# Cross-attention mask added on TensorE as -1e9, second gates moved into the scans, in an eight-core transformer kernel

**Profiler page.** The page is one execution under the profiler, slowest core; times in us unless marked ns, Lnnn a source line. Parts: engine busy times, 40 slices in busy tenths (PEclk is TensorE's granted clock), DMA queues, the critical chain, the costliest instruction groups (busy, mean ns, idle before and its releaser), DMA issues.

```text
span 195.6 us, 2792 instructions; the slowest of 8 cores (191.3 to 195.6 us)
## 1 busy us (share of the span) xinstructions
PE 164.2 (84%) x905; PEld 97.2 (50%) x905; DVE 138.9 (71%) x290; ACT 108.3 (55%) x282; POOL 78.7 (40%) x77
## 2 busy tenths in 40 slices
PE   7689475799798659999785988789989999789992
PEld 2268351235454425554442944256456796345940
DVE  4757999999999999976797249766972006346445
ACT  3149996955976448897658077104826440139200
POOL 1117236749977665673532019702342000018010
PEclk9979889699999996999999699789999999999999
DMA  5899950000000000021003000000000000000000
GB/s 79 224 325 336 313 205 3 2 0 8 16 16 15 12 0 3 0 65 44 0 2 96 15 0 0 3 0 0 2 0 3 0 0 3 0 0 3 0 0 15
DMA packets 6894, 8.85 MB, mean 45 GB/s; under 512 B 2912, under 2 KB 5728, under 8 KB 6624
## 3 DMA queue, kind: packets, MB, share of 16 engines
q1 hardware_dynamic: 6880, 8.68, 15.2%
HBM read 7.24 MB, written 0.07 MB: 37 GB/s over the span
## 4 chain that ended last, share of the span: by engine, by line
PE 36%; DVE 21%; issue 18%; ACT 13%; POOL 8%; DMA 2%; POOLq 0%; DVEq 0%; SPq 0%; ACTq 0%
PE ps L1417 34%; DVE hst L746 6%; POOL hc L504 3%; ACT ps L1174 3%; DMA x_res<-x 2%; ACT att L1316 2%; DVE xn L610 1%; PE ps L1425 1%; ACT hst L1304 1%; DVE relu_u L880 1%; DVE att L372 1%; POOL rstd L417 1%; POOL att L355 1%; DVE dbu L756 1%; DVE hc L975 1%
## 5 line engine op out<-in xcount | busy, mean ns | idle before, releaser
L504 POOL TENSOR_TENSOR hc<-hst,cbc 128x1024 f32<-128x1024 f32 x14 | 33.0, 2360 | 18.4 <-DVE hst L746 18.4
L1417 PE MATMUL ps<-hc,w_first 128*128 128x512 f32 x64 | 33.5, 652 | 2.6 <-POOL hc L504 2.6
L1174 ACT ACTIVATE ps<-delta,acol 128x256 f32<-128x256 f32 x64 | 27.2, 472 | 7.0 <-DVE hst L746 6.9
L417 POOL TENSOR_TENSOR rstd<-veps,mhalf 128x2 f32<-128x2 f32 x10 | 7.1, 713 | 56.8 <-DVE veps L605 56.8
L746 DVE TENSOR_TENSOR_SCAN hst<-ps,hst,dbu 128x512 f32<-128x512 f32 x16 | 20.2, 1275 | 1.1 <-ACT ps L1174 1.1
L731 DVE TENSOR_TENSOR dbu<-du,ps 128x1024 f32<-128x1024 f32 x16 | 19.4, 1218 | 1.4
L746 DVE TENSOR_TENSOR_SCAN hst<-ps,dbu 128x512 f32<-128x512 f32 x16 | 19.1, 1212 | 0.0
L1417 PE MATMUL ps<-parts 128*128 128x512 bf16 x63 | 17.7, 419 | 1.2 <-DVE parts L618 1.2
L1417 PEld LDWEIGHTS ps<-hc,w_first 128*128 128x128 f32 x64 | 11.7, 200 | 13.9 <-issue 9.3
L1417 PE MATMUL ps<-parts,pickb 128*128 128x256 bf16 x64 | 11.0, 281 | 7.6 <-ACT cbc L1187 7.5
L1417 PEld LDWEIGHTS ps<-parts,pickb 128*128 128x128 bf16 x64 | 5.8, 102 | 14.1 <-ACT cbc L1187 9.5
(11 more groups left out here) (229 smaller groups left out, 350.7 us busy)
## 6 DMA issues: line engine op xcount, KB each, us to landing
w_soft<-pack_soft SPq DMA_DIRECT2D x1, 2060.0 KB, 16.7
w_xatt<-pack_xatt SPq DMA_DIRECT2D x1, 1041.0 KB, 11.9
q_slots<-qparts SPq DMA_DIRECT2D x16, 64.0 KB, 2.6
w_linatt<-pack_linatt SPq DMA_DIRECT2D x1, 897.0 KB, 19.5
w_moe<-pack_moe SPq DMA_DIRECT2D x1, 588.0 KB, 18.0
w_moe<-pack_moe SPq DMA_DIRECT2D x1, 580.0 KB, 19.7
w_mixer<-pack_mixer SPq DMA_DIRECT2D x1, 552.0 KB, 7.8
w_inner<-pack_inner SPq DMA_DIRECT2D x1, 512.0 KB, 6.0
```

The lines of the kernel that those rows point to most:

```text
L417: nc.gpsimd.tensor_tensor(rstd[:, b, :], veps[:, b, :], mhalf[:, :], ALU.pow).then_inc(s["rstd_ready"], 1)
L504: nc.gpsimd.tensor_tensor(hc[:, p % 2], hst[:, 2 * i:2 * i + 2], cbc[:, p % 2].rearrange("p k (o t) -> p k o t", o=1) .to_broadcast([P, 2, ...
L1174: ins = a.activation(ps[:, DA_BANK[k], dh * S + dh:(dh + 1) * S], delta[:, b, dh, dh:S], ACT.Exp, scale=acol[:, dh, n:n + 1])
L1417: return nc.tensor.matmul(out, lhsT, rhs, start=start, stop=stop, **kw)
```

**Old kernel.**

| | us |
|---|---|
| median of 3 runs | 198.52 (198.01 to 198.94) |
| the profiled execution's own time | 197.34 |
| its span on the slowest core | 195.6 (cores 191.3 to 195.6) |
| PE, DVE, ACT, POOL busy | 164.2, 138.9, 108.3, 78.7 |

**Reference program.**

```python
# L0 attn: selective scan, gated
delta = softplus(dt_raw @ W_dt.T + b_dt)
h = exp(delta * A) * h + delta * B_ssm * x_conv        # over 512 steps, 256 channels x 16 states
y = (einsum(h, C_ssm) + x_conv * D) * silu(z)
out = y @ W_out.T
# L0 xattn: 16 heads of 8
scores = einsum('bhqd,bhkd->bhqk', q, k) * SCALE
scores = where(mask == 0, -1e9, scores)
attn = silu(scores)                                    # no softmax: a masked weight is 0
out = einsum('bhqk,bhkd->bhqd', attn, v)
```

**Patch.** GpSimd turns the integer mask into -1e9 or 0 in bf16 (two instructions among block 1's scans, in place of one in the prologue), and a matmul by a bf16 identity writes it into each score bank, onto which the scores are then summed; SiLU gives the masked weights directly. All 24 mask multiplications go. The gates of block 1 are multiplied on TensorE in pair 9, copied by ScalarE, and get their SiLU behind the scans. GpSimd's row masking of `xc` is split in two and stands first, with its input loaded earlier. Edge additions come after the second scan of a pair instead of the first. Five weight-preparation units move one pair forward and one query copy one pair back. After the scans, GpSimd's fills and VectorE's output copies and first expert sums take other places.

```diff
@@ SOFT_AT
-SOFT_AT = (5, 6, 7, 8, 11, 12, 13, 14, 15)
+SOFT_AT = (5, 6, 7, 8, 10, 11, 12, 13, 14)
@@ sync
+                if pk == "inner":
+                    sp.dma_start(valid[:, :], valid_d).then_inc(s["ld_valid"], 16)
                 if pk == "mixer":
-                    sp.dma_start(valid[:, :], valid_d).then_inc(s["ld_valid"], 16)
@@ gpsimd
             def masked_rows(b):
...
+                for dh in range(DH):
+                    pool.wait_ge(s["xc_ready"], DH * b + dh + 1)
+                    ins = nc.gpsimd.tensor_tensor(
+                        xcm[:, b, dh].rearrange("p (t c) -> p t c", c=P), xc[:, b, dh].rearrange("p (t c) -> p t c", c=P),
+                        valid[:, b * TT:(b + 1) * TT].rearrange("p (t u) -> p t u", u=1).to_broadcast([P, TT, P]),
+                        ALU.mult)
-            pool.wait_ge(s["ld_mask"], 32)
-            nc.gpsimd.tensor_scalar(keep[:, :, :, :], mask_i[:, :, :, :], 0.0, 0.0, ALU.is_equal,
-                                    ALU.is_equal).then_inc(s["keep_ready"], 1)
+            def mask_terms(b):
+                pool.wait_ge(s["ld_mask"], 32)
+                nc.gpsimd.tensor_scalar(masked[:, :, b, :], mask_i[:, :, b, :], 0.0, MASKED_SCORE, ALU.is_equal,
+                                        ALU.mult).then_inc(s["masked_ready"], 1)
...
+                if p == PAIRS + 1:
+                    mask_terms(0)
+                if p == PAIRS + 3:
+                    mask_terms(1)
...
-            mask_unit(0, 1, pool, nc.gpsimd)
             norm(1, 1)
-            for g in range(1, G):
-                mask_unit(g, 1, pool, nc.gpsimd)
-            norm(2, 0)
-            for g in range(G):
-                mask_unit(G + g, 1, pool, nc.gpsimd)
             nc.gpsimd.memset(tails[:, :, :, KR:32], 0.0).then_inc(s["pads_zeroed"], 1)
             nc.gpsimd.memset(vaug[:, :, :, :], 0.0).then_inc(s["zeroed"], 1)
             pool.wait_ge(s["zeroed"], 2)
             nc.gpsimd.memset(vaug[:, :, :, HD:HD + 1], 1.0).then_inc(s["zeroed"], 1)
+            norm(2, 0)
@@ vector
             v.tensor_copy(pickb[:, :], m["pick"])
+            v.tensor_copy(identb[:, :], ident).then_inc(s["identb_ready"], 1)
...
                 scan(p, 0)
-                if PAIRS <= p + 1 < NB * PAIRS:
-                    add_edges(p + 1)
...
                 scan(p, 1)
+                if PAIRS <= p + 1 < NB * PAIRS:
+                    add_edges(p + 1)
...
-            mask_unit(0, 0, dve, v)
             mixed(1)
             moments(1, 1)
-            mask_unit(0, 2, dve, v)
             scaled(1, 1)
-            mask_weights(1)
-            mask_weights(2)
             outputs(0, 0)
             split_queries(1)
-            mask_weights(3)
             outputs(0, 1)
...
             choose(2, 0)
-            mask_weights(G)
-            mask_weights(G + 1)
-            for g in range(2, G):
-                mask_weights(G + g)
-                outputs(1, g - 2)
-            outputs(1, G - 2)
-            outputs(1, G - 1)
             weigh_half(2, 0, 0, 0)
+            outputs(1, 0)
             weigh_half(2, 0, 0, 1)
+            for g in range(1, G):
+                outputs(1, g)
@@ scalar
             def gates(b):
                 act.wait_ge(s["z_psum"], b + 1)
+                if b:
+                    act.wait_ge(s["z_copied"], b)
+                    a.activation(zs[:, b], zs[:, b], ACT.Silu).then_inc(s["zs_ready"], 1)
+                    return
...
             gates(0)
-            gates(1)
             load_exp_tables()
...
+                if p == PAIRS + 1:
+                    act.wait_ge(s["z_psum"], NB)
+                    a.copy(zs[:, 1].rearrange("p a t -> p (a t)"), ps[:, GATE_BANK[1], :]).then_inc(s["z_copied"], 1)
...
-                if p == PAIRS + 6:
+                if p == PAIRS + 7:
                     act.wait_ge(s["xq_rest"], 1)
                     a.copy(qparts[:, 0, 1, :], q_rest[:, 0]).then_inc(s["xq_middle"], 1)
-            a.activation(warm[:, :], sq_shift[:, 0:1], ACT.Silu)
+            gates(1)
             query_sums(0)
@@ tensor
             def steps(b):
                 pe.wait_ge(s["xc_ready"], DH * (b + 1))
-                if b:
-                    pe.wait_ge(s["zs_ready"], NB)
...
             gates(0)
-            gates(1)
...
                 if p == PAIRS + 1:
                     skipped(1)
+                    pe.wait_ge(s["su_ready"], SOFT_AT.index(PAIRS) + 1)
+                    gates(1)
...
             def scores(b, g):
                 if g == 0:
+                    pe.wait_ge(s["masked_ready"], b + 1)
+                    pe.wait_ge(s["identb_ready"], 1)
...
+                    n = 2 if i < 2 else 1
+                    mm(ps[:, bank, 0:n * S].rearrange("p (j t) -> p j t", j=n), identb[:, :],
+                       masked[:, i // 2, b:b + 1, :].to_broadcast([P, n, S]), stop=False, skip_group_check=True)
                     if i < 2:
...
                             ins = mm(ps[:, bank, half_cols(k)], kz[:, h % 2, h // 2, :], q_slots[:, b, h // 2, :],
-                                     skip_group_check=True)
+                                     start=False, skip_group_check=True)
...
             def values(b, g):
...
-                pe.wait_ge(s["xm_ready0"], 2 * (n + 1))
-                pe.wait_ge(s["xm_ready1"], n + 1)
+                pe.wait_ge(s["xa_ready"], 3 * (n + 1))
```

More of the change, by code:

```diff
@@ L54 @@
 LARGEST_LOG = 81.8
+MASKED_SCORE = -1e9
 WARM_START, WARM_ROWS, WARM_COPY, WARM_NORM, WARM_GATHER = 10, 1, 2, 9, 4
@@ L182, in build @@
         valid = sb("valid_tile", [P, TILES])
-        keep = sb("keep", [P, 2, NB, S], BF16)
+        masked = sb("masked", [P, 2, NB, S], BF16)
+        identb = sb("identb", [P, P], BF16)
         pickb = sb("pickb", [P, 32], BF16)
@@ L286, in build @@
             zeroed parts_zeroed kz_zeroed rest_ready part_middle sq_term consts mv_ready var_ready rstd_ready shift_ready xn_ready xt_psum xt_ready res
-            skip_ready wconv_ready rows_psum taps_added aexp acol_ready conv_psum z_psum xc_ready xcm_ready zs_ready
+            skip_ready wconv_ready rows_psum taps_added aexp acol_ready conv_psum z_psum z_copied xc_ready xcm_ready zs_ready
             ssm_psum dt_psum part_hi parts_ready relu_ready exp_ready soft_ready small_ready log_ready lr_ready du_ready delta_ready
             b_psum c_psum da_ready c_ready dbu_ready h_ready hc_ready first_hc_ready last_hc_ready y_added
-            edge_decays edges_ready edge_added yg_ready mix_out keep_ready
-            xm_ready0 xm_ready1
+            edge_decays edges_ready edge_added yg_ready mix_out masked_ready identb_ready
             xk_full xk_high xk_rest xk_middle xk_low xk_slots xq_full xq_high xq_rest xq_middle xq_low xq_slots0 xq_slots1
@@ L363, in weighed @@
                 eng.wait_ge(s["weighed"], 4 * (VECTOR_UNITS.index(n) + 1))
[L365 to L373, removed]
         @block.sync
@@ L424, in masked_rows @@
             def masked_rows(b):
-                pool.wait_ge(s["xc_ready"], DH * (b + 1))
                 pool.wait_ge(s["ld_valid"], 16)
[L428 to L431, removed]
+                for dh in range(DH):
[4 more added lines that the diff above has]
+                        ALU.mult)
+                ins.then_inc(s["xcm_ready"], 1)
             def step_sizes(b):
@@ L912, in add_silu @@
                 v.tensor_tensor(rows_of(b), ps[:, SILU_OUT_BANK[b], 0:S], rows_of(b), ALU.add).then_inc(s["res"], 1)
-            def mask_weights(n):
-                mask_unit(n, 0, dve, v)
-                mask_unit(n, 2, dve, v)
-            mask_unit(0, 0, dve, v)
             mixed(1)
             moments(1, 1)
-            mask_unit(0, 2, dve, v)
             scaled(1, 1)
-            mask_weights(1)
-            mask_weights(2)
             outputs(0, 0)
             split_queries(1)
-            mask_weights(3)
             outputs(0, 1)
@@ L1508, in _ @@
             pe.wait_ge(s["ld_xatt"], 16)
+            pe.wait_ge(s["zs_ready"], 1)
             mm(ps[:, SILU_K_BANK, 0:KPAD], xa["wk"], xa["ctx"]).then_inc(s["xk_psum"], 1)
@@ L1563, in soft_unit @@
             def soft_unit(u):
+                if u == SOFT_AT.index(PAIRS + 2):
+                    pe.wait_ge(s["z_copied"], 1)
                 if u == 0:
@@ L1647, in scores @@
                             ins = mm(ps[64 * k:64 * k + 64, bank, 0:S], kz_last[:, hp].rearrange("p j k -> p (j k)"),
-                                     q_slots[:, b, hp, :], skip_group_check=True)
+                                     q_slots[:, b, hp, :], start=False, skip_group_check=True)
                     ins.then_inc(s["xs_psum"], 1)
```

**Outcome.** Faster: a run takes 2.9% less time than it did.

The changed kernel takes 192.92 us (192.40 to 193.15, 4 runs) against 198.73 us (198.01 to 199.31), a ratio of 0.9705 with the 95% interval 0.9666 to 0.9745. Measured again beside other runs of the kernel before (197.61 us) it took 193.03 us, ratio 0.9783 (0.9729 to 0.9837). The later runs are compared with that second pair.

What follows compares the result with a forecast made beforehand. VectorE was taken as nearly always busy in block 1's scans, TensorE as the bound in attention's block 1. Prologue 1.0, scans 1.2 and block 0 2.2 made 4.4 us off 198.5: 194.1, shaded to 194.6, range 192.2 to 198.0.

Steps and rivals of the forecast that it cites:

- the prologue: Before the first scan: VectorE's wait and a little of the cast go without GpSimd's mask conversion; 1.0 us off.
- the scans: Block 1's scans, VectorE nearly always busy: edge additions moved, query copy moved; net 1.2 us off.
- block 0 of attention: Waits for the second norm and last values mostly close, against 24 mask matmuls; 2.2 us net off.
- the edge additions: Block 1's scans: behind the second scan they start ahead of GpSimd's next product; about 0.9 us off, few tenths more elsewhere.
- the gate SiLU that ScalarE lost: Prologue: ScalarE has one gate SiLU less ahead of its table load; counted within the 1.0 us.
- Query copy: Block 1's scans: moved to the last pair, it makes its transfers later and takes back some 0.3 us.
- two idle times of TensorE: Attention: masks delay the second norm (idle 1.86 us) and block 0's last values (1.77 us); both should mostly close.
- shading for collisions not seen: Whole kernel: the forecast moved from 194.1 to 194.6 us for collisions not seen.
- Block 1: Block 1 of attention: nearly nothing gained, since TensorE becomes the bound there.
- The price of the mask matmuls: Attention, TensorE: 0.65 us a group, 5.2 us for all eight, partly in idle time.
- a rising clock: Attention: with TensorE denser, its clock, 0.89 to 0.92 before, should rise; no separate time given.

**Why the prediction came out near the time, and which of its steps were wrong.**

The kernel was forecast at 194.6 us and takes 192.9 to 193.0, 4.6 us less than the kernel before when both are run together. The mechanisms of the prologue and the scans were right. That the sum came out well is in part luck: 2.2 us forecast for block 0 of attention did not come, and 1.6 us between the blocks and most of a microsecond more at the edge additions came unforeseen.

**The main cause** is two things. The larger is where the edge additions stand, the two-column additions that carry block 0's states into block 1's scans. With them alone put back between the two scans of a pair, the kernel took 195.3 us instead of 193.0, and block 1's scans took 31.1 us again instead of 29.2. The second is the mask on TensorE. With the weights multiplied on VectorE and GpSimd again, and the order of these engines behind the scans as before, it took 194.0 and 195.2 us, about 1.6 us more. The conversion put back in the prologue cost 0.6 us, inside the scatter of its runs, and 0.54 us in its stage. All three undone together gave 197.9 us, ratio 1.0019 (0.9974 to 1.0063) to the kernel before: the rest of the change, taken together, has no gain that can be seen.

**Edge additions: right mechanism, mis-sized.** The prediction took 0.9 us from the one addition of 1.07 us beside a GpSimd product, and a few tenths for the rest, about 1.5 us, of which it took off 0.3 us for a query copy to come to 1.2. It expected the additions, moved behind the second scan, to start ahead of GpSimd's next product. They do: all eight take 0.13 to 0.14 us on every core. But the term is 2.3 us, because that one row was not the only collision. Of the eight additions of the kernel before, the first also took about 0.6 us on seven cores and the last 0.65 on two, beside other GpSimd products; all eight together took 1.6 us more than in the changed kernel (mean of the cores), and 2.05 us more when they alone were put back. The Trainium skill, "SBUF — State Buffer", section "Who interferes with whom", says that a VectorE instruction with two SBUF inputs contends with a GpSimd instruction that reads SBUF, and that the loser blocks for all of it. The trace agrees: with the additions put back, one that began at 62.20 beside a product of 62.15 to 63.25 ended at 63.27. But it does not agree for every such pair: on core 2 of the kernel before GpSimd converted the mask, an SBUF tile, from 13.14 to 16.80, and there VectorE's two-input subtraction began at 14.68 and took 0.42 us, as it does alone.

**Prologue: right.** Forecast 1.0 us, measured 0.92 (10.21 to 9.29 us from the first SiLU to the first `dbu`). The conversion alone gives 0.54 of it. The forecast rested on a subtraction of 1.14 us beside the row masking and "a little" of the cast ahead of it. On the slowest core of the kernel before the cast was no small part:

```profile
16.62 0.95 DVE L663 CAST parts<-yg 64x256 bf16<-64x256 f32 x1
```

In the changed kernel the cast takes 0.29 and the subtraction 0.42 us, together 1.38 less, which is more than the 1.2 us by which this core's prologue got shorter. So the trace leaves nothing for the gate SiLU that ScalarE lost, which the prediction also counted.

**Query copy: right sign, a little small.** Forecast a cost of 0.3 us. With the copy alone put back one pair earlier the kernel took 192.0 us, and the stages are 0.5 us shorter together. In the last pair it lets five transfers queue behind the scans: the last is issued at 87.7 and lands 2.4 us later, and the first scores start at 90.4, where TensorE had ended the last sums of the scans at 89.2.

**Block 0 of attention: wrong.** The largest term, 2.2 us, rested on two idle times of TensorE closing once the mask multiplications were gone, the one for the second norm and the one for the last values. The last values' wait did close. But block 0 came out 0.3 to 0.9 us longer. The step that failed is the norm's. In the kernel before, a mask product on GpSimd stretched VectorE's two normalisations to 1.43 us; it is gone, but the diff also moved GpSimd's fills right behind the reciprocal root, and the fill of 1.80 us, which starts with the two normalisations, stretches them to 1.98 us on all eight cores, where they take 0.60 with nothing beside them. TensorE then idled 1.78 us, had already idled 1.27 for the query transfers, and on four cores, in the repeated measurement on seven, it fell to the lower clock for a part of the block: 15.8 us there, 14.2 on the others. With the fills alone moved ahead of the norm the kernel took 190.2 us, and block 0 12.8 us on every core. So the mask route does gain 1.7 us there against the 14.5 of the kernel before at full clock; the fill hid it. The prediction had no term for the fills, only 0.5 us of shading for collisions not seen. In the kernel before, a fill of 1.80 us ran beside two mask products without delaying them (1.01 us for the two on core 0). The same section of the Trainium skill accounts for both rows: a two-input product contends only with GpSimd instructions that read SBUF, which a fill does not, while a `tensor_scalar` in a two-port mode contends with any. That these normalisations ran in such a mode is not shown by a run.

**Block 1: right for the block, wrong for the stretch ahead of it.** "Nearly nothing" holds: 12.45 us before and 12.41 after at full clock. The price of the mask matmuls was right too: the three of a group take about 0.63 us in the dense stretch, forecast 0.65, and fill what was idle time. What the sum lacked is the stretch between the blocks, 8.07 to 6.48 us with the same work. It ran at a granted clock of 0.79 to 0.80 on all eight cores behind the old waits, and of 1.00 behind a TensorE that no longer waits in the last half of block 0. The prediction named a rising clock but gave it no stretch and no number. With the mask as a factor again this stretch had 0.79 on four cores only; the other four had lost the clock already in block 0. So the sum over all three stretches says more: at full clock throughout, block 0, the stretch between and block 1 take 14.49 + 6.47 + 12.45 = 33.41 us with the masks multiplied and 14.19 + 6.47 + 12.41 = 33.07 as changed. Nearly all that the mask on TensorE gains in the kernel as changed is clock; with the fills moved as well the three take 31.7.

**What to carry to other kernels.**

Where a small SBUF-to-SBUF instruction of VectorE can stand at several places in its queue, put it where GpSimd is about to start, not where it may be in the middle of a product: two columns cost 0.14 us at the first place and up to 1.07 us at the second. When work leaves GpSimd, look at what moves up into its place and which VectorE instruction starts with it: the fill that did nothing to two products cost a normalisation 1.4 us. And price a removed wait of TensorE with the stretch behind it, at both clock levels.

**What the runs showed that was not expected.**

- An idle time of TensorE can be paid for once more behind it, and not on every core: the same program took 14.2 or 15.8 us in block 0, depending on whether the core was granted 1.00 or 0.89 there, on four cores of eight in one execution and seven in another. With the idle time for the norm down from 1.78 to 0.41 us all eight took 12.8 us, at 1.00.
- The edge addition behind the second scan costs VectorE's queue next to nothing: from the end of the second scan to the next `dbu` 0.10 us pass with the addition between them, and mostly 0.10 to 0.15 where there is none. On the slowest core the second scan ends at 59.36, the addition runs from 59.28 to 59.41, and the next `dbu` starts at 59.46.
- Not every pair of a two-input VectorE instruction and a GpSimd instruction that reads SBUF got in each other's way: beside a product of two f32 tiles an addition of two columns took up to 1.07 us, beside the conversion of the int32 mask a subtraction of 256 columns took 0.42 us, its time alone.
